# One stored transfer per graph, zeroing in larger transfers, and GpSimd's two indirect transfers set apart

## The chip, the core and the metric

The kernel runs on one core of one Trainium2 chip. The metric is the device time of one execution in microseconds. Before the change it is 1255.78 us, the median of three runs (1255.45 to 1257.47). The core has five engines with instruction streams of their own (TensorE, VectorE, ScalarE, GpSimd, SyncE) and 16 DMA engines. They meet through semaphores that the kernel sets and waits on by hand.

## What is computed

Four layers act on 64 graphs of 128 nodes with 256 features each; every layer adds its result to its input.

```
x = x + L0_gnn(layernorm(x))    # adj @ x, scores, softmax over the graph's nodes, times x @ Wv
x = x + L0_ffn(layernorm(x))    # 8 experts of 256x256, all computed, mixed by gate weights
x = x + L1_gnn(layernorm(x))    # three graph convolutions: adj @ h @ W + b, relu between them
x = x + L1_ffn(layernorm(x))    # 8 experts (256 -> 1024 -> 256, gelu); two per token, for the
                                # first 2048 tokens, which are the first 16 graphs
```

The last layer's tokens are routed. Their rows are scattered to a list sorted by expert, worked on in 23 tiles of 256 rows, and gathered back. (The reference shapes the routed lists for 2048 tokens; that is what the kernel's 16 graphs of routing stand for.)

## The kernel before

Every engine has a program written out by hand in `build`; the order on an engine is the order in which its function issues, and each engine steps through the graphs at its own pace behind its waits.

Phase 1 runs over the graphs once. For graph n, SyncE (`load1`, lines 362 to 368) loads x into one of four buffers `xa` and the adjacency into one of two buffers `adjin`. VectorE takes the statistics (`stats_first`, two graphs ahead), normalises (`norm_first`, one graph ahead) and forms the low half `xT_lo`. In its function `both` (line 1053) the dot product `dot(n-2)` stands behind `stats_first(n+2)`. TensorE turns x and the adjacency (`turn`) and then multiplies the graph before it (`products`, line 1390); these six 128x512 matmuls wait for the dot product of the graph two before (`w_dotted`). ScalarE evicts: the high half `xT_hi` (line 742), the turned adjacency into one of four buffers `adjT_st` (744), the masked adjacency (746), the aggregate (756), and the values into one of four buffers `v_st` (758). GpSimd computes the reciprocal deviation (334, 337) and, for graphs 10 to 25, the low half of a slice of the expert weights (584). ScalarE casts a slice of those weights at graphs 8 to 23 (769).

SyncE also stores both kept results to DRAM, for phase 2: `stash(g)` waits for `adjT_kept` and stores the turned adjacency (64 KB), then waits for `v_kept` and stores the values (128 KB). It stands right behind the loads of graph g+3, in the same queue. For graphs 2 to 47, `load_and_zero` then stores one block of 128 KB of zeros into `routed_x`; the scattered rows are written there later. So SyncE has five transfers for each of these graphs and four for each later one:

```
load1(g)                      # line 404: xa, adjin
stash(g.plus(-3))             # line 406: turned_adj, values
sp.dma_start(xg[...], zeros)  # line 411, to graph 47
```

Phase 2 steps through the graphs again, with the other layers pipelined over three steps. GpSimd's `step` (line 619) is: `add_b3`, `attend` (the sum x1 for two graphs ahead, line 608), in some steps `scatter` or `gather`, `split_agg(2, g-2)` (line 600), the reciprocal deviation of normalisation "c", `split_agg(1, g-1)` (line 600), and that of "d". `split_agg` makes `aT_lo` from ScalarE's `aT` (line 818), and TensorE's `support` of that layer waits for it. `scatter` copies a graph's two slot columns and issues two indirect transfers from GpSimd, one behind the other (line 644); it is in the 16 steps 3 to 18, for the graph three before. `gather` (line 654) does the same for reading; it is in every second step of the 32 steps 26 to 57. Between steps 21 and 22 the 23 expert tiles are worked on. VectorE's `merge` (line 1190) comes once in each step, so the starts of this line tell the steps' lengths.

Of the kernel before, what the change touches and what calls it, by code (L numbers as in the profile page):

```python
# [26 lines left out]
F32 = mybir.dt.float32  # L27
# [3 lines left out]
P = 128  # L31
# [61 lines left out]
def build(nc, x, adj, nodemask, Wqk, Wv, W_gate, b_gate, W_thr, b_thr, W_exp, b_exp,  # L93
          W1, b1, W2, b2, W3, b3, moe_weights, moe_indices, moe_w1, moe_w2, out):
    B, N, D = x.shape
# [17 lines left out]
    vd = nc.dram_tensor("values", [B, P, D], F32)  # L113
    td = nc.dram_tensor("turned_adj", [B, P, P], F32)

    ctx = ExitStack()
    with ctx:
        def sb(name, shape, dt=F32, stack=ctx):
            return stack.enter_context(nc.sbuf_tensor(name, shape, dt))
# [62 lines left out]
        v_st = [sb(f"v_st{i}", [P, D], F32, phase1) for i in range(4)]  # L182
        adjT_st = [sb(f"adjT_st{i}", [P, P], F32, phase1) for i in range(4)]
# [168 lines left out]
        def _(sp):  # L352
# [41 lines left out]

            def stash(g):
                sp.wait_ge(sem("adjT_kept"), g.n + 1)
                sp.dma_start(td[bass.ds(g.n, 1)].rearrange("o p d -> (o p) d"), adjT_st[g.slot][:, :]).then_inc(
                    sem(f"stashed{g.slot}"), 16)
                sp.wait_ge(sem("v_kept"), g.n + 1)
                sp.dma_start(vd[bass.ds(g.n, 1)].rearrange("o p d -> (o p) d"), v_st[g.slot][:, :]).then_inc(  # L400
                    sem(f"stashed{g.slot}"), 16)

            def load_and_stash(g):
                load1(g)
                if not isinstance(g.n, int) or g.n >= 3:
                    stash(g.plus(-3))

            def load_and_zero(g):

                load_and_stash(g)  # L410
                sp.dma_start(xg[bass.ds((g.n - 2) * P, P), :], zeros[:, :]).then_inc(sem("slots_zeroed"), 16)
# [6 lines left out]
            for n in range(B - 3, B):  # L418
                stash(Graph(n, n // 2, n % 2))
            for i in range(4):  # L420
                sp.wait_ge(sem(f"stashed{i}"), 32 * (B // 4))
            phase_end(sp, 2)

            def load2(g):
                wait_from(sp, sem("x1_ready"), g.n - 1)
                sp.dma_start(vin[g.par][:, :], vd[bass.ds(g.n, 1)].rearrange("o p d -> (o p) d")).then_inc(
                    sem(f"x_in{g.par}"), 16)
                sp.dma_start(xin[g.par][:, :], x[bass.ds(g.n, 1)].rearrange("o p d -> (o p) d")).then_inc(
                    sem(f"x_in{g.par}"), 16)

            def load_adj(g):
                wait_from(sp, sem("agg2_done"), g.n - 1)
                sp.dma_start(adjTs[g.par][:, :], td[bass.ds(g.n, 1)].rearrange("o p d -> (o p) d")).then_inc(
                    sem(f"adjT_in{g.par}"), 16)

            def store(g):
# [105 lines left out]
        def _(pool):  # L542
# [74 lines left out]


            def step(g, nx2=True, b1=True, b2=True, routed=None, rows=None, summed=None):
                if b1:  # L620
                    add_b3(g.plus(-1))
                if nx2:
                    attend(g.plus(2))
                if routed is not None:
                    scatter(routed)
                if summed is not None:
                    gather(summed)
                if b2:
                    split_agg(2, g.plus(-2))
                if nx2:  # L630
                    norm_rstd(pool, LNA, "c", g.n + 2)
                if rows is not None:
                    rstd_rows(rows)
                if b1:
                    split_agg(1, g.plus(-1))
                norm_rstd(pool, LNB, "d", g.n)

            def scatter(g):

                own_wait(pool, (sem("scattered"), g.n * (16 * TOP)))  # L640
                nc.gpsimd.tensor_copy(sidx[:, :], slot_i[:, bass.ds(g.n * TOP, TOP)]).then_inc(sem("sidx_ready"), 1)
                own_wait(pool, (sem("x3_ready"), g.n + 1), (sem("sidx_ready"), g.n + 1))
                for k in range(TOP):
                    nc.gpsimd.indirect_dma_start(
                        out=xg[:, :], out_offset=bass.IndirectOffsetOnAxis(ap=sidx[:, k:k + 1], axis=0),
                        in_=xo[g.par][:, :], in_offset=None).then_inc(sem("scattered"), 16)

            def gather(t):

                own_wait(pool, (sem("fy_in"), t * (16 * TOP)), (sem("f2"), t))  # L650
                nc.gpsimd.tensor_copy(fslot[:, :], slot_i[:, bass.ds(t * TOP, TOP)]).then_inc(sem("gidx_ready"), 1)
                own_wait(pool, (sem("gidx_ready"), t + 1))
                for k in range(TOP):
                    nc.gpsimd.indirect_dma_start(  # L654
                        out=fy[k][:, :], out_offset=None, in_=yg[:, :],
                        in_offset=bass.IndirectOffsetOnAxis(ap=fslot[:, k:k + 1], axis=0)).then_inc(sem("fy_in"), 16)

            def step_and_scatter(g):
                step(g, routed=g.plus(-3))
# [27 lines left out]
            pool.wait_ge(sem("slots_zeroed"), 16 * TILES * HALVES)  # L687
# [31 lines left out]
        def _(act):  # L719
# [19 lines left out]
            def first(g):  # L739
                act.wait_ge(sem("a_turned"), g.n + 1)  # L740
                wait_from(act, sem("qv_done"), g.n - 1)
                nc.scalar.copy(xT_hi[g.par][:, :], bank[g.par][:, 0:D]).then_inc(sem("a_hi"), 1)
                wait_from(act, sem(f"stashed{g.slot}"), g.quarter * 32)
                nc.scalar.copy(adjT_st[g.slot][:, :], bank[2 + g.par][:, 0:P]).then_inc(sem("adjT_kept"), 1)
# [8 lines left out]
            def second(g):  # L753
                act.wait_ge(sem("agg_done"), g.n + 1)
                wait_from(act, sem("w_dotted"), g.n - 1)
                nc.scalar.copy(agg_sb[g.par][:, :], bank[6 + g.par][:, 0:D]).then_inc(sem("agg_kept"), 1)
                act.wait_ge(sem("qv_done"), g.n + 1)
                nc.scalar.copy(v_st[g.slot][:, :], bank[4 + g.par][:, D:2 * D]).then_inc(sem("v_kept"), 1)

            def both(g):  # L760
                first(g)
# [886 lines left out]
```

## Time and profile before

| | us |
|---|---|
| median of three runs | 1255.78 |
| the profiled execution's own time | 1256.64 |
| its span in the trace | 1254.5 |
| phase 1, about | 0 to 233 |
| phase 2, steps 0 to 21 | 233 to 486 |
| the 23 expert tiles | 486 to 770 |
| phase 2, steps 22 to 63, and the end | 770 to 1254 |

| engine | busy us | share of the span |
|---|---|---|
| TensorE matmul | 1137.1 | 91% |
| VectorE | 907.0 | 72% |
| ScalarE | 577.7 | 46% |
| GpSimd | 627.0 | 50% |

The shares are means over stages that differ: TensorE is at nine tenths or more in most of the 40 slices from the seventh on, and at seven to eight tenths in phase 1. In the rows below an engine's name is followed by the line, the operation and its output and inputs; a bracket at the end tells how long the engine sat idle before it and what ended that. SPq is SyncE's queue of transfers. DMA instructions of GpSimd show the time in which it makes the descriptors, not the transfer.

### The profile page before, as it was taken

What the parts mean: (1) busy time and instruction counts of PE and PEld (TensorE: products, weight loads), DVE (VectorE), ACT (ScalarE), POOL (GpSimd) and SP (SyncE); (2) the same over time, 40 slices, a digit from 0 to 9 for tenths busy, and PEclk for the clock granted to TensorE, in tenths of its full rate; (3) what the DMA queues carried; (4) which work ended last, traced back from release to release, by engine and by line L of the source; (5) the groups of instructions that cost most, each with busy time, mean ns of one, the idle gap of its engine ahead of it and who ended that gap; (6) DMA issues with size and microseconds to landing.
All of it is one profiled execution on the core that took longest, in us unless ns stands there. A gap on an engine that the chain in (4) does not pass through costs nothing.

```text
span 1254.5 us, 28405 instructions
## 1 busy us (share of the span) xinstructions
PE 1137.1 (91%) x7123; PEld 978.9 (78%) x7123; DVE 907.0 (72%) x2584; ACT 577.7 (46%) x1571; POOL 627.0 (50%) x960
## 2 busy tenths in 40 slices
PE   3788788599999997999999999999999999999996
PEld 2455455487888877999999998888878888788885
DVE  6566555487778786577777775687887878878883
ACT  2555445233333335667676775333333333333332
POOL 3243222145556555677776764345454454555442
PEclk8999999799999998999999999999999999999998
DMA  5455544411122121666667663122121122212100
GB/s 156 151 163 163 159 155 135 151 33 61 65 69 69 62 91 44 203 210 209 218 207 229 202 222 108 39 65 69 61 77 59 60 65 69 69 61 70 54 21 20
DMA packets 139536, 137.84 MB, mean 110 GB/s; under 512 B 17164, under 2 KB 131304, under 8 KB 139496
## 3 DMA queue, kind: packets, MB, share of 16 engines
q1 hardware_dynamic: 136424, 129.00, 33.0%
q0 software_dynamic: 3072, 8.39, 1.9%
q8 instruction: 15, 0.25, 0.1%
q14 instruction: 25, 0.20, 0.1%
HBM read 98.02 MB, written 39.32 MB: 109 GB/s over the span
## 4 chain that ended last, share of the span: by engine, by line
PE 34%; issue 14%; DVE 8%; POOL 5%; ACT 2%; POOLq 1%; DVEq 1%; DMA 0%; ACTq 0%; SPq 0%
PE bank L88 10%; PE bank L90 9%; PE bank L89 9%; PE bank L1478 3%; DVE msplit L1286 2%; POOL aT_lo L600 1%; DVE msplit L1279 1%; POOL x L608 1%; POOL fy L654 1%; DVE statsb L324 1%; DVE x L1190 1%; ACT msplit L871 1%; PE bank L1543 0%; DMA wraw<-in_L_ffn_w_dram 0%; POOL rstdm L337 0%
## 5 line engine op out<-in xcount | busy, mean ns | idle before, releaser
L88 PE MATMUL bank<-wsplit,xT_lo 128*128 128x512 f32 x512 | 209.3, 409 | 1.6 <-ACT my L897 1.6
L89 PE MATMUL bank<-wsplit,xT_hi 128*128 128x512 f32 x512 | 203.1, 397 | 0.0
L90 PE MATMUL bank<-wsplit,xT_hi 128*128 128x512 f32 x512 | 202.8, 396 | 0.0
L600 POOL TENSOR_TENSOR aT_lo<-aT,aT_hi 128x256 fp32r<-128x256 f32 x128 | 95.7, 747 | 214.3 <-ACT aT L818 211.3
L813 ACT CAST aT_hi<-bank 128x256 fp32r<-128x256 f32 x192 | 71.6, 373 | 256.3 <-PE bank L1478 255.6
L669 POOL TENSOR_TENSOR h_lo<-hf,h_hi 128x512 fp32r<-128x512 f32 x92 | 159.4, 1761 | 35.7 <-ACT hf L892 35.5
L1181 DVE SCALAR_TENSOR_TENSOR even<-bank,gw,even 128x256 f32<-128x256 f32 x320 | 153.6, 480 | 9.5 <-PE bank L90 3.1
L88 PE MATMUL bank<-gnn_hi,aT_lo 128*128 128x256 f32 x384 | 112.9, 294 | 23.2 <-POOL aT_lo L600 23.1
L90 PEld LDWEIGHTS bank<-wsplit,xT_hi 128*128 128x128 f32 x512 | 96.5, 188 | 23.6
L88 PE MATMUL bank<-mT_hi,msplit 128*128 128x256 f32 x368 | 106.9, 291 | 6.5 <-issue 4.6
L90 PE MATMUL bank<-gnn_hi,aT_hi 128*128 128x256 f32 x384 | 108.8, 283 | 0.0
L89 PE MATMUL bank<-gnn_lo,aT_hi 128*128 128x256 f32 x384 | 108.7, 283 | 0.0
L334 POOL TENSOR_SCALAR veps<-mv 128x1 f32<-128x1 f32 x128 | 28.7, 224 | 157.1 <-DVE mv L328 150.2
L88 PE MATMUL bank<-msplit,h_lo 128*128 128x256 f32 x368 | 106.2, 289 | 0.4
L88 PEld LDWEIGHTS bank<-wsplit,xT_lo 128*128 128x128 f32 x512 | 97.6, 191 | 11.0 <-issue 1.8
L88 PEld LDWEIGHTS bank<-gnn_hi,aT_lo 128*128 128x128 f32 x384 | 73.0, 190 | 42.4 <-POOL aT_lo L600 38.1
L89 PE MATMUL bank<-mT_lo,msplit 128*128 128x256 f32 x368 | 105.7, 287 | 0.0
L90 PE MATMUL bank<-mT_hi,msplit 128*128 128x256 f32 x368 | 105.7, 287 | 0.0
L90 PE MATMUL bank<-msplit,h_hi 128*128 128x256 f32 x368 | 104.1, 283 | 0.0
L89 PE MATMUL bank<-msplit,h_hi 128*128 128x256 f32 x368 | 104.1, 283 | 0.0
L89 PEld LDWEIGHTS bank<-wsplit,xT_hi 128*128 128x128 f32 x512 | 97.2, 190 | 8.6
L824 ACT ACTIVATE hid<-bank 128x256 f32<-128x256 f32 x128 | 47.8, 373 | 120.1 <-PE bank L90 120.1
(193 smaller groups left out, 3220.0 us busy)
## 6 DMA issues: line engine op xcount, KB each, us to landing
wraw<-in_L_ffn_w_dram SPq DMA_DIRECT2D x46, 1024.0 KB, 5.3
xa<-in_x_dram SPq DMA_DIRECT2D x64, 128.0 KB, 2.1
values<-v_st SPq DMA_DIRECT2D x64, 128.0 KB, 1.7
vin<-values SPq DMA_DIRECT2D x64, 128.0 KB
xin<-in_x_dram SPq DMA_DIRECT2D x64, 128.0 KB
out_dram<-xo SPq DMA_DIRECT2D x64, 128.0 KB, 1.7
routed_x<-zeros SPq DMA_DIRECT2D x46, 128.0 KB, 1.7
mx<-routed_x SPq DMA_DIRECT2D x23, 256.0 KB, 2.7
```

What stands on the lines that cost most here:

```text
L88: pe.matmul(out, lhs_lo, rhs_hi, start=first, stop=False)
L89: pe.matmul(out, lhs_hi, rhs_lo, start=False, stop=False)
L90: return pe.matmul(out, lhs_hi, rhs_hi, start=False, stop=last)
L324: nc.vector.bn_stats(st[:, :], src).then_inc(step, 1)
L334: nc.gpsimd.tensor_scalar(veps[:, :], mean_var[:, 1:2], EPS, None, ALU.add).then_inc(sem(name + "_veps"), 1)
L600: nc.gpsimd.tensor_tensor(aT_lo[l][:, :], aT[l][:, :], aT_hi[l][:, :].bitcast(F32), ALU.subtract).then_inc(sem(f"aT{l}_split"), 1)
L669: nc.gpsimd.tensor_tensor(h_lo[g.par][:, q * 512:(q + 1) * 512], hf[q][:, :], h_hi[g.par][:, q * 512:(q + 1) * 512].bitcast(F32), ALU.subt ...
L813: high = nc.scalar.copy(aT_hi[l][:, :], bank[7][:, 0:D])
L824: nc.scalar.activation(hid[l][:, :], bank[SUPPORT_BANK[l]][:, 0:D], ACT.Relu).then_inc(sem(f"hid{l}_ready"), 1)
L1181: nc.vector.scalar_tensor_tensor(out=dst[:, :], in0=bank[EXPERT_BANK[c]][:, h * D:(h + 1) * D], scalar=gw[g.par][:, e:e + 1], in1=start[:, ...
L1286: last = nc.vector.tensor_tensor(msplit[:, lo:lo + HW // 2], wraw[:, HW + q * HW // 2:HW + (q + 1) * HW // 2], msplit[:, lo - HW:lo - HW / ...
L1478: last = nc.tensor.matmul(bank[7][:, c * P:(c + 1) * P], src[:, c * P:(c + 1) * P], adjTs[g.par][:, :], start=True, stop=True)
```

## The change

In phase 1 the values and the turned adjacency go to one buffer `st` (128 x 384) and from there to one DRAM tensor `kept`, in one transfer of 192 KB; it now stands behind the loads of graph g+4 instead of g+3. ScalarE's waits on the buffers count accordingly. The zeros leave in 23 transfers of 256 KB, at every second graph, instead of 46 of 128 KB. In phase 2 the slot copies move to the head of GpSimd's step, the first indirect transfer stays ahead of `split_agg(2)`, and the second moves behind the reciprocal of "c", ahead of `split_agg(1)`.

```diff
 def stash(g):
     sp.wait_ge(sem("adjT_kept"), g.n + 1)
-    sp.dma_start(td[bass.ds(g.n, 1)]..., adjT_st[g.slot][:, :]).then_inc(sem(f"stashed{g.slot}"), 16)
     sp.wait_ge(sem("v_kept"), g.n + 1)
-    sp.dma_start(vd[bass.ds(g.n, 1)]..., v_st[g.slot][:, :]).then_inc(sem(f"stashed{g.slot}"), 16)
+    sp.dma_start(kept[bass.ds(g.n, 1)]..., st[g.slot][:, :]).then_inc(sem(f"stashed{g.slot}"), 16)
 def load_and_stash(g):
     load1(g)
-    if not isinstance(g.n, int) or g.n >= 3:
-        stash(g.plus(-3))
+    if not isinstance(g.n, int) or g.n >= 4:
+        stash(g.plus(-4))
 def load_and_zero(g):
     load_and_stash(g)
-    sp.dma_start(xg[bass.ds((g.n - 2) * P, P), :], zeros[:, :])...
+    if g.par == 0:
+        sp.dma_start(xg[bass.ds((g.half - 1) * SLOTS, SLOTS), :]..., zeros broadcast to [P, HALVES, D])...
...
 # ScalarE, phase 1
-wait_from(act, sem(f"stashed{g.slot}"), g.quarter * 32)
-nc.scalar.copy(adjT_st[g.slot][:, :], bank[2 + g.par][:, 0:P])...
+wait_from(act, sem(f"stashed{g.slot}"), g.quarter * 16)
+nc.scalar.copy(st[g.slot][:, D:D + P], bank[2 + g.par][:, 0:P])...
...
 # GpSimd, phase 2
 def step(g, ..., routed=None, rows=None, summed=None):
+    if routed is not None: slots_out(routed)
+    if summed is not None: slots_in(summed)
     if b1: add_b3(g.plus(-1))
     if nx2: attend(g.plus(2))
-    if routed is not None: scatter(routed)
-    if summed is not None: gather(summed)
+    if routed is not None: scatter(routed, 0)
+    if summed is not None: gather(summed, 0)
     if b2: split_agg(2, g.plus(-2))
     if nx2: norm_rstd(pool, LNA, "c", g.n + 2)
     if rows is not None: rstd_rows(rows)
+    if routed is not None: scatter(routed, 1)
+    if summed is not None: gather(summed, 1)
     if b1: split_agg(1, g.plus(-1))
     norm_rstd(pool, LNB, "d", g.n)
```

`slots_out` and `slots_in` hold the wait for the last transfers and the slot copy; `scatter(g, k)` and `gather(t, k)` hold the remaining waits and the k-th indirect transfer. The wait for the zeros counts 23 transfers instead of 46, and phase 2 reads values and adjacency from the two parts of `kept`.

## Rows read from the trace of the kernel before

**Rows 1.** Three windows of phase 1, line 742 alone: window and length, ScalarE busy and count, clock, DMA
```profile
53.90:110.60 56.70, 6.70 (x18) 1.00 0.52 162
110.60:181.90 71.30, 8.19 (x22) 1.00 0.52 160
181.90:225.20 43.30, 5.58 (x15) 1.00 0.43 132
```
**Rows 2.** Waits, 110.7 to 182: engine, line, releaser: us in total, times, longest
```profile
DVE stats L324 <- DMA xa<-in_x_dram: 19.1, 22, 1.4
```
**Rows 3.** The waits from 182 to 225.3
```profile
DVE stats L324 <- DMA xa<-in_x_dram: 7.9, 7, 1.2
```
**Rows 4.** The waits from 53.9 to 110.6
```profile
DVE stats L324 <- DMA xa<-in_x_dram: 7.5, 12, 1.0
```
**Rows 5.** Timeline while zeroing: start, us, engine, instruction, idle before and its releaser
```profile
97.26 0.37 ACT L758 COPY v_st<-bank 128x256 f32<-128x256 f32 x1 [1.36 <-PE bank L90]
...
97.66 0.36 SPq L400 DMA_DIRECT2D values<-v_st  x1
...
98.21 0.33 SPq L411 DMA_DIRECT2D routed_x<-zeros  x1
...
99.13 0.35 SPq L364 DMA_DIRECT2D xa<-in_x_dram  x1
...
101.17 0.43 DVE L324 BATCH_NORM_STATS2 stats<-xa 128x6 f32<-128x256 f32 x1 [1.03 <-DMA xa<-in_x_dram]
...
103.75 0.37 ACT L758 COPY v_st<-bank 128x256 f32<-128x256 f32 x1 [1.36 <-PE bank L90]
```
**Rows 6.** Timeline behind the zeroing, VectorE in a graph without a late load
```profile
180.81 0.41 DVE L344 TENSOR_SCALAR xn<-xa,mv,rstd 128x256 f32<-128x256 f32 x1 [0.54 <-POOL rstd L337]
...
183.10 0.41 DVE L344 TENSOR_SCALAR xn<-xa,mv,rstd 128x256 f32<-128x256 f32 x1
```
**Rows 7.** Line 364 (128 KB load of xa), 110 to 182: issue to landing
```profile
DMA to landing us min/median/max: 2.0/2.1/2.2
```
**Rows 8.** The page's DMA issues: count, KB each, median us to landing
```profile
values<-v_st SPq DMA_DIRECT2D x64, 128.0 KB, 1.7
```
**Rows 9.** Line 451 (256 KB load of mx), 500 to 760: issue to landing
```profile
DMA to landing us min/median/max: 2.6/2.7/3.9
```
**Rows 10.** Windows of phase 2, line 1190 alone, cut from merge to merge; columns as before
```profile
329.35:440.90 111.55, 4.25 (x10) 1.00 0.19 65
864.80:1152.15 287.35, 10.98 (x26) 1.00 0.21 65
1184.15:1214.75 30.60, 1.28 (x3) 1.00 0.09 28
```
**Rows 11.** Timeline of a scatter step
```profile
381.08 1.11 POOL L644 DMA_INDIRECT routed_x<-xo,sidx  x1 [0.84 <-issue]
...
384.28 0.39 PE L88 MATMUL bank<-gnn_hi,aT_lo 128*128 128x256 f32 x1 [0.58 <-POOL aT_lo L600]
```
**Rows 12.** Timeline of a step with a gather
```profile
918.32 0.39 PE L88 MATMUL bank<-gnn_hi,aT_lo 128*128 128x256 f32 x1 [0.68 <-POOL aT_lo L600]
```
**Rows 13.** Timeline of a step without indirect transfers
```profile
1186.76 0.28 PE L88 MATMUL bank<-gnn_hi,aT_lo 128*128 128x256 f32 x1
...
1188.07 0.73 POOL L614 TENSOR_TENSOR x2b<-x,b_all 128x256 f32<-128x256 f32 x1 [1.00 <-DVE xo L1207]
...
1191.72 0.73 POOL L600 TENSOR_TENSOR aT_lo<-aT,aT_hi 128x256 fp32r<-128x256 f32 x1 [2.22 <-ACT aT L818]
...
1192.78 0.28 PE L88 MATMUL bank<-gnn_hi,aT_lo 128*128 128x256 f32 x1
...
1195.56 0.74 POOL L600 TENSOR_TENSOR aT_lo<-aT,aT_hi 128x256 fp32r<-128x256 f32 x1 [2.25 <-ACT aT L818]
```
**Rows 14.** Line 644 (scatter), 300 to 420: issue to landing
```profile
DMA to landing us min/median/max: 2.4/2.5/2.9
```
**Rows 15.** Timeline, the first indirect transfer of the run
```profile
280.67 1.25 POOL L644 DMA_INDIRECT routed_x<-xo,sidx  x1 [0.97 <-issue]
```

More of the change, by code:

```diff
@@ L112, in build @@
     yg = nc.dram_tensor("routed_y", [TILES * SLOTS, D], F32)
-    vd = nc.dram_tensor("values", [B, P, D], F32)
-    td = nc.dram_tensor("turned_adj", [B, P, P], F32)
+    kept = nc.dram_tensor("kept", [B, P, D + P], F32)
     ctx = ExitStack()
@@ L181, in build @@
         xa = [sb(f"xa{i}", [P, D], F32, phase1) for i in range(4)]
-        v_st = [sb(f"v_st{i}", [P, D], F32, phase1) for i in range(4)]
-        adjT_st = [sb(f"adjT_st{i}", [P, P], F32, phase1) for i in range(4)]
+        st = [sb(f"st{i}", [P, D + P], F32, phase1) for i in range(4)]
         phase1.close()
@@ L396, in stash @@
                 sp.wait_ge(sem("adjT_kept"), g.n + 1)
-                sp.dma_start(td[bass.ds(g.n, 1)].rearrange("o p d -> (o p) d"), adjT_st[g.slot][:, :]).then_inc(
-                    sem(f"stashed{g.slot}"), 16)
                 sp.wait_ge(sem("v_kept"), g.n + 1)
-                sp.dma_start(vd[bass.ds(g.n, 1)].rearrange("o p d -> (o p) d"), v_st[g.slot][:, :]).then_inc(
+                sp.dma_start(kept[bass.ds(g.n, 1)].rearrange("o p d -> (o p) d"), st[g.slot][:, :]).then_inc(
                     sem(f"stashed{g.slot}"), 16)
@@ L417, in _ @@
             fours_of_graphs(sp, load_and_stash, zeroed_by, B)
-            for n in range(B - 3, B):
+            for n in range(B - 4, B):
                 stash(Graph(n, n // 2, n % 2))
             for i in range(4):
-                sp.wait_ge(sem(f"stashed{i}"), 32 * (B // 4))
+                sp.wait_ge(sem(f"stashed{i}"), 16 * (B // 4))
             phase_end(sp, 2)
@@ L619, in step @@
             def step(g, nx2=True, b1=True, b2=True, routed=None, rows=None, summed=None):
+                if routed is not None:
+                    slots_out(routed)
+                if summed is not None:
+                    slots_in(summed)
                 if b1:
@@ L624, in step @@
                 if routed is not None:
-                    scatter(routed)
+                    scatter(routed, 0)
                 if summed is not None:
-                    gather(summed)
+                    gather(summed, 0)
                 if b2:
@@ L633, in step @@
                     rstd_rows(rows)
+                if routed is not None:
+                    scatter(routed, 1)
+                if summed is not None:
+                    gather(summed, 1)
                 if b1:
@@ L636, in step, with slots_out, scatter, slots_in @@
                 norm_rstd(pool, LNB, "d", g.n)
-            def scatter(g):
+            def slots_out(g):
                 own_wait(pool, (sem("scattered"), g.n * (16 * TOP)))
                 nc.gpsimd.tensor_copy(sidx[:, :], slot_i[:, bass.ds(g.n * TOP, TOP)]).then_inc(sem("sidx_ready"), 1)
+            def scatter(g, k):
                 own_wait(pool, (sem("x3_ready"), g.n + 1), (sem("sidx_ready"), g.n + 1))
[L643 to L648, printed above, removed]
+                nc.gpsimd.indirect_dma_start(
+                    out=xg[:, :], out_offset=bass.IndirectOffsetOnAxis(ap=sidx[:, k:k + 1], axis=0),
+                    in_=xo[g.par][:, :], in_offset=None).then_inc(sem("scattered"), 16)
+            def slots_in(t):
                 own_wait(pool, (sem("fy_in"), t * (16 * TOP)), (sem("f2"), t))
                 nc.gpsimd.tensor_copy(fslot[:, :], slot_i[:, bass.ds(t * TOP, TOP)]).then_inc(sem("gidx_ready"), 1)
+            def gather(t, k):
                 own_wait(pool, (sem("gidx_ready"), t + 1))
[L653 to L656, printed above, removed]
+                nc.gpsimd.indirect_dma_start(
+                    out=fy[k][:, :], out_offset=None, in_=yg[:, :],
+                    in_offset=bass.IndirectOffsetOnAxis(ap=fslot[:, k:k + 1], axis=0)).then_inc(sem("fy_in"), 16)
             def step_and_scatter(g):
@@ L686, in _ @@
             step(Graph(2, 1, 0))
-            pool.wait_ge(sem("slots_zeroed"), 16 * TILES * HALVES)
+            pool.wait_ge(sem("slots_zeroed"), 16 * TILES)
             step_and_scatter(Graph(3, 1, 1))
@@ L742, in first @@
                 nc.scalar.copy(xT_hi[g.par][:, :], bank[g.par][:, 0:D]).then_inc(sem("a_hi"), 1)
-                wait_from(act, sem(f"stashed{g.slot}"), g.quarter * 32)
-                nc.scalar.copy(adjT_st[g.slot][:, :], bank[2 + g.par][:, 0:P]).then_inc(sem("adjT_kept"), 1)
+                wait_from(act, sem(f"stashed{g.slot}"), g.quarter * 16)
+                nc.scalar.copy(st[g.slot][:, D:D + P], bank[2 + g.par][:, 0:P]).then_inc(sem("adjT_kept"), 1)
                 wait_from(act, sem("agg_done"), g.n - 1)
@@ L757, in second @@
                 act.wait_ge(sem("qv_done"), g.n + 1)
-                nc.scalar.copy(v_st[g.slot][:, :], bank[4 + g.par][:, D:2 * D]).then_inc(sem("v_kept"), 1)
+                nc.scalar.copy(st[g.slot][:, 0:D], bank[4 + g.par][:, D:2 * D]).then_inc(sem("v_kept"), 1)
             def both(g):
```

8 lines of the change are left out of this document (5 added, 3 removed).

## The prediction, made blind

> **What bounds the kernel now.** I read the table of busy time first, then phase 1 by windows and waits, then single steps of phase 2 in the timeline. TensorE is busy 91% of the span, but the change touches two places where it is not.
>
> In phase 1 the copy of `xT_hi` comes once per graph, so windows cut at that line give the pace: 18 graphs in 56.70 us (3.15 each, while the expert weights are split), 22 in 71.30 (3.24 each), and 15 in 43.30 (2.89 each, zeroing over) [rows 1]. No engine fills such a period. The waits say why: in the middle stretch VectorE's statistics wait 19.1 us for the load of xa, at all 22 graphs [rows 2], and the dot product, which TensorE needs, stands behind these statistics. The same wait is 7.9 us in the last stretch and 7.5 in the first [rows 3, 4].
>
> The load is late because of what is ahead of it in SyncE's queue. The timeline closes the circle: ScalarE copies the values of graph k at 97.26, SyncE had waited for it and issues their store at 97.66, the zeros at 98.21, the load of xa for graph k+4 at 99.13; it lands at 101.17, 1.03 us after VectorE was ready; behind the statistics come the dot product of graph k and TensorE's matmuls of graph k+2, and ScalarE copies the values of graph k+2 at 103.75 [rows 5]. That is 6.49 us for two graphs, which is the measured pace (2 x 3.24 = 6.48). The circle sets it.
>
> In phase 2 I cut windows at the merges: ten steps with a scatter take 111.55 us (11.16 each), 26 steps with a gather in every second 287.35 (22.10 a pair), three plain ones 30.60 (10.20 each) [rows 10]. In the scatter step TensorE waits 0.58 us for `aT_lo` of layer 2, which GpSimd makes only after both indirect transfers [rows 11]; with a gather it is 0.68 [rows 12].
>
> **Phase 1, part by part.** *Removed:* one issue in SyncE's queue per graph, and half a zeroing issue. Neighbouring issues are 0.55 us apart (97.66 to 98.21) [rows 5], so five per graph (2.75 us) become three and a half (1.93). SyncE is no longer near the bound.
>
> *Moved:* the store of graph k now stands behind the loads of k+4, so the load behind it is that of xa for k+5. Its statistics precede the dot product of k+1, and the circle closes on the values of k+3. It is as long as before: 6.49 us, where two issues (store, zeros) lie in it, as at every second graph now. I add 0.6 for the larger zeros ahead: a load of 256 KB lands in 2.7 us, one of 128 KB in 2.1 [rows 9, 7]. Then it is 7.1 us for three graphs, 2.4 each, instead of 3.24.
>
> *New bound.* With no late load, VectorE and GpSimd go round in 2.29 us (normalisation to normalisation, 180.81 to 183.10) [rows 6]. Taking each stretch without its wait for the load gives (71.3 - 19.1)/22 = 2.37, (43.3 - 7.9)/15 = 2.36 and (56.7 - 7.5)/18 = 2.73 us [rows 1 to 4]; in the last the weights' split stands beside. There is one more chain. The adjacency load of graph n waits until graph n-2 is turned; behind it come the store, at even n the zeros, and xa of n+1: 3 issues x 0.55 = 1.65, landing 2.1 [rows 7], plus up to 0.6 behind the zeros, so 4.35 us after the turning. VectorE wants it about 2 periods less 0.5 later (one pass over xn before the turning), so the period must be 2.4 there. For the middle stretch I take 2.45, and the others as computed.
>
> Sum: 22 x 2.45 = 53.9, down 17.4; 15 x 2.36 = 35.4, down 7.9; 18 x 2.75 = 49.5, down 7.2. Together -32.5 us. Ends: -17 if half of the 34.5 us of waits stays; -37 if 37 graphs run at 2.29 (down 30) and the weights' stretch loses its whole wait (down 7.5).
>
> *Waits added:* ScalarE's copy of the turned adjacency waits for a buffer whose store now stands behind this graph's own loads. Store n-4 is issued 0.55 us after the adjacency load, which follows the turning of n-2. With 1.7 us to land for 128 KB [rows 8] and some 0.3 for 64 KB more, it is done about 2.6 us after that turning; the copy is due two periods later (4.7). Nothing; it would cost if the store took 2 us longer, and what is queued behind it on ScalarE is the masked adjacency, for which TensorE waits. Reading `kept` in phase 2 has rows as long as before: nothing. One more store stays for the end of phase 1, beside the softmax chain: between 0 and 0.6 us (one issue); I take 0.
>
> **Phase 2, part by part.** *The holes.* In a plain step GpSimd is idle 1.00 us ahead of `x2b`, 2.22 ahead of the first `aT_lo` and 2.25 ahead of the second [rows 13]. Before, both indirect transfers stood in the first of the two long holes, and the first alone, with the gap ahead of it, takes 0.84 + 1.11 = 1.95 us [rows 11]. Now each long hole gets one. I take 1.95 for each, under 2.22 and 2.25. The slowest in the trace is 0.97 + 1.25 = 2.22 [rows 15]. The slot copy goes into the hole of 1.00. Its wait is for the second transfer of the step before: that starts some 1.3 us ahead of the end of the long hole (1195.56 - 2.25 + 0.84 = 1194.15) and lands at most 2.9 later [rows 14], at 1197.05. GpSimd comes to the slot copy at 1188.07 - 1.00 + 10.20 = 1197.27 and has the microsecond left. Hidden; bounds 0 to 0.2 per step.
>
> *What becomes late next.* `aT_lo` of layer 2 is ready at 1191.72 + 0.73 = 1192.45, and TensorE uses it at 1192.78 [rows 13]: 0.33 to spare. So a scatter step becomes a plain one: 11.16 - 10.20 = 0.96, times 16 = 15.4 us. In a gather pair the same wait goes, 0.1 longer, which I price as the scatter's, 0.95; the rest of 22.10 - 20.40 = 1.70 is VectorE's two weighted sums, which stay. 16 x 0.95 = 15.2. Together -30.6 us. Should the sums be hidden too, it is 16 x 0.75 = 12 more; they were not touched, so I leave that out. Ends: -15 if the second place costs half of it back; -32 at the top. SyncE's load of the first tile's rows waits for the last scatter, which comes about 3 us later, some 12 us ahead of its use: nothing, or at worst what SyncE's next adjacency load has no room for, below 1 us.
>
> **The sum** is -63.1 us. Against the profiled execution's 1256.64 (span 1254.5) that gives 1193.5; the median of the runs is 0.9 lower, 1192.7. I forecast 1193 us. The clock of TensorE stands at 1.00 (2.4 GHz) in all the stretches used [rows 1], so no term is at the lower level.
>
> **A page against the trace.** The load of xa lands in 2.0 to 2.2 us at 160 GB/s [rows 7, 1]. At 2.45 us a graph the same 512 KB per graph make 214 GB/s. In the expert tiles a load of 256 KB took up to 3.9 us, with 2.7 as the median [rows 9].
>
> The Trainium skill ("DMA: Bandwidth & Descriptors", Latency and other measured facts) states that HBM's access latency is 0.2 us on average and 2 us at high load. An estimate by that page would add up to 1.8 us to each load.
>
> **The rivals.**
> 1. *Loads get slower with the denser traffic.* If xa lands in 3.9 instead of 2.1, the circle of three graphs is 6.5 + 1.8 = 8.3, 2.77 each; with some queueing 2.8 in the middle stretch (down 9.7), 2.9 in the weights' stretch (4.5), 2.4 in the last (7). Then phase 1 gives -21 and the whole 1204. For it: the 3.9 above. Against: the median 2.7 there is what 256 KB cost.
> 2. *GpSimd's second place costs.* If the second transfer overruns its hole and `split_agg(1)` and "d" come late, half of phase 2's gain stays: -15.5 - 32.5 gives 1208. Against: 1.95 is under 2.25, and TensorE's matmul on it comes at 1186.76 + 10.20 = 1196.96, 0.66 us after its end at 1196.30 [rows 13]. Both rivals together: -36.5, 1219.
> 3. *Slower.* The same place, with a large price. GpSimd's hole and TensorE's slack are 2.25 + 0.66 = 2.9 us [rows 13]. If an indirect transfer there needs more, each of 32 steps loses the excess. It eats the 63.1 us from an excess of 2.0, that is from 4.9 us a transfer. At 5.4 us: 32 x 2.5 = 80, a time of 1273. The trace's slowest is 2.22, so this is unlikely.
> 4. *Nothing moves,* since another wait takes the place of each: 1255. Against: GpSimd's holes and the circle of 2.29 us are seen [rows 13, 6].
>
> **Chances.** The forecast (1182 to 1200) 0.57; rival 1 0.17; rival 2 0.12; both 0.06; rival 4 0.03; rival 3 0.03; faster than 1182 0.02. The range for 8 in 10 reaches from 1181 to 1213. What a measurement can tell from no change is about 0.2%, 2.5 us. Faster 0.95, the same 0.02, slower 0.03.
>
> **What the profile would show.** Right: the wait of the statistics for xa nearly gone, `xT_hi` 2.3 to 2.5 us apart after graph 26, steps of 10.1 to 10.2 us with a scatter and pairs of 21.1 with a gather, no wait of TensorE for line 600, and GpSimd's two indirect transfers some 3.5 us apart. Wrong: loads of xa that land in 3 us or more; ScalarE waiting at the turned adjacency for a store; GpSimd idle at the slot copy for the scatter before; layer 1's matmuls waiting for `aT_lo`.

## The result, and the profile after

The changed kernel takes 1187.71 us, the median of four runs (1186.65 to 1188.33), against 1255.62 us for the kernel before on the same chip (1253.93 to 1257.47). The ratio is 0.9458, with a 95% interval of 0.9442 to 0.9474: 67.9 us less. The forecast was 1193, in a range from 1181 to 1213. The profiled execution took 1186.65 us, with a span of 1184.5; the span before was 1254.5, so the trace has 70.0 us less. It is accounted for as follows, with the copy of `xT_hi` (now line 753) as the mark in phase 1 and the merge (now line 1201) in phase 2.

| stretch | before us | after us | difference | forecast |
|---|---|---|---|---|
| start to the copy for graph 8 | 53.9 | 49.2 | -4.7 | none |
| graphs 8 to 26 (weights split) | 56.70 | 48.15 | -8.6 | -7.2 |
| graphs 26 to 48 | 71.30 | 52.75 | -18.5 | -17.4 |
| graphs 48 to 63 | 43.30 | 34.15 | -9.2 | -7.9 |
| graph 63 to the first merge | 30.1 | 29.4 | -0.7 | none |
| merges 0 to 21, with 16 scatter steps | 230.6 | 216.8 | -13.8 | -15.4 |
| merges 21 to 22, the expert tiles | 298.8 | 297.3 | -1.5 | none |
| merges 22 to 63, with 16 gather pairs | 449.2 | 434.1 | -15.1 | -15.2 |
| behind the last merge | 20.4 | 22.5 | +2.1 | none |

The table of busy time, from the page of the changed kernel, has about the same work on every engine in a shorter span:

```profile
PE 1119.9 (95%) x7123; PEld 983.4 (83%) x7123; DVE 899.8 (76%) x2584; ACT 574.4 (48%) x1571; POOL 634.9 (54%) x960
```

**Phase 1.** The windows of the changed kernel, cut at the same graphs as [rows 1], with the same columns:

```profile
49.20:97.35 48.15, 6.70 (x18) 1.00 0.59 189
97.35:150.10 52.75, 8.19 (x22) 1.00 0.67 214
150.10:184.25 34.15, 5.58 (x15) 1.00 0.52 167
```

That is 2.67, 2.40 and 2.28 us per graph, against 3.15, 3.24 and 2.89. The waits of the middle stretch (in all, times, longest) name what is left:

```profile
POOL veps L332 <- DVE mv L326: 33.7, 22, 1.9
ACT st L769 <- PE bank L90: 18.8, 22, 1.1
DVE xn L342 <- POOL rstd L335: 7.5, 17, 0.5
...
DVE stats L322 <- DMA xa<-in_x_dram: 1.3, 5, 0.4
```

The statistics' wait for xa was 19.1 us at 22 graphs [rows 2] and is 1.3 at five. VectorE now waits for GpSimd's reciprocal deviation instead, as it does in the ring of [rows 6]. The timeline shows the queue at work (columns as in [rows 5]):

```profile
120.71 0.37 ACT L769 COPY st<-bank 128x256 f32<-128x256 f32 x1 [0.78 <-PE bank L90]
...
121.36 0.33 SPq L365 DMA_DIRECT2D adjin<-in_adj_dram  x1
...
122.04 0.36 SPq L396 DMA_DIRECT2D kept<-st  x1
...
122.60 0.40 SPq L408 DMA_DIRECT2D routed_x<-zeros  x1
...
123.19 0.35 SPq L362 DMA_DIRECT2D xa<-in_x_dram  x1
...
123.77 0.35 SPq L365 DMA_DIRECT2D adjin<-in_adj_dram  x1
...
125.62 0.43 DVE L322 BATCH_NORM_STATS2 stats<-xa 128x6 f32<-128x256 f32 x1 [0.35 <-DMA xa<-in_x_dram]
```

ScalarE's copy of the values at 120.71 no longer releases their store at once: the adjacency load stands ahead, and when the store is issued at 122.04 its data have been ready for about 1 us. The load of xa at 123.19 (for the graph five behind the stored one) is used at 125.62, 0.35 us after VectorE was ready, where it had been 1.03. The landing of line 362 (the load of xa) from 97 to 150 us:

```profile
DMA to landing us min/median/max: 1.9/2.2/2.4
```

At 214 GB/s the median rose by 0.1 us from the 2.1 at 160 GB/s [rows 7, 1]. The page's DMA issues (count, KB each, median us to landing) have the two larger transfers:

```profile
kept<-st SPq DMA_DIRECT2D x64, 192.0 KB, 1.9
...
routed_x<-zeros SPq DMA_DIRECT2D x23, 256.0 KB, 2.2
```

**Phase 2.** The windows from merge to merge, which answer to [rows 10]:

```profile
283.80:386.55 102.75, 4.25 (x10) 1.00 0.21 70
806.10:1081.05 274.95, 10.98 (x26) 1.00 0.22 68
1112.00:1142.60 30.60, 1.27 (x3) 1.00 0.09 28
```

A scatter step takes 10.27 us (11.16 before), a pair with a gather 21.15 (22.10), a plain step 10.20 as before. GpSimd in a scatter step:

```profile
317.58 0.17 POOL L648 COPY sidx<-slot_i 128x2 int32 x1
...
320.32 1.11 POOL L653 DMA_INDIRECT routed_x<-xo,sidx  x1 [0.17 <-issue]
...
322.33 0.73 POOL L599 TENSOR_TENSOR aT_lo<-aT,aT_hi 128x256 fp32r<-128x256 f32 x1 [0.90 <-ACT aT L829]
...
324.12 1.09 POOL L653 DMA_INDIRECT routed_x<-xo,sidx  x1 [0.20 <-issue]
```

The first transfer takes 0.17 + 1.11 = 1.28 us instead of 0.84 + 1.11 [rows 11], and behind it GpSimd is still idle for 0.90 us before ScalarE's `aT` is there: room that a longer gap ahead of the transfer could have used. The page's group of TensorE's matmuls on `aT_lo` says of the whole run that the wait is gone: 1.5 us of idle time put down to line 599 now, 23.1 to line 600 before.

```profile
L88 PE MATMUL bank<-gnn_hi,aT_lo 128*128 128x256 f32 x384 | 110.5, 288 | 1.6 <-POOL aT_lo L599 1.5
```

### The profile page after: what moved, and what is told of

It reads as the page before. It is cut to its first block, busy times and chain, and to the rows that moved or that the text cites. A ratio compares the mean times of both kernels' runs of the same rounds, so it can differ in the third digit from the quotient of the medians.

```text
span 1184.5 us, 28326 instructions
## 1 busy us (share of the span) xinstructions
PE 1119.9 (95%) x7123; PEld 983.4 (83%) x7123; DVE 899.8 (76%) x2584; ACT 574.4 (48%) x1571; POOL 634.9 (54%) x960
## 4 chain that ended last, share of the span: by engine, by line
PE 74%; DVE 10%; issue 8%; POOL 3%; ACT 2%; DMA 1%; DVEq 1%; SPq 0%; POOLq 0%; ACTq 0%
PE bank L88 20%; PE bank L89 19%; PE bank L90 19%; PE bank L1489 6%; PE bank L1404 2%; DVE msplit L1297 2%; PE bank L1506 2%; DVE msplit L1290 1%; PE bank L1390 1%; PE bank L1471 1%; PE bank L1444 1%; DVE xn L342 1%; DVE even L1192 1%; POOL rstd L335 1%; PE bank L1433 1%
## 5 line engine op out<-in xcount | busy, mean ns | idle before, releaser
L88 PE MATMUL bank<-gnn_hi,aT_lo 128*128 128x256 f32 x384 | 110.5, 288 | 1.6 <-POOL aT_lo L599 1.5
L1489 PEld LDWEIGHTS bank<-adjTs,hid 128*128 128x128 f32 x512 | 77.5, 193 | 13.3 <-issue 1.2
```

The lines of the kernel that those rows point to most:

```text
L88: pe.matmul(out, lhs_lo, rhs_hi, start=first, stop=False)
L1489: last = nc.tensor.matmul(bank[7][:, c * P:(c + 1) * P], src[:, c * P:(c + 1) * P], adjTs[g.par][:, :], start=True, stop=True)
```

## The experiments

The theory: phase 1 gains because the store left the circle of store, load of xa, statistics, dot product and values; its place behind g+4 does it, and fewer issues in SyncE's queue matter only once the place is changed. Phase 2 gains because each of GpSimd's two long holes gets one indirect transfer. The rivals: the gain of phase 1 comes from having fewer transfers, wherever they stand; the gain of phase 2 comes from the slot copy's earlier place, not from the split. Each ratio is against the kernel before on the same chip; paces are for the three stretches of phase 1, as above.

**Each half alone.** First the changed kernel with GpSimd's old step, in which `scatter` is the slot copy and both transfers (the gather likewise):

```diff
 def step(g, ...):
-    if routed is not None: slots_out(routed)
     ...
-    if routed is not None: scatter(routed, 0)
+    if routed is not None: scatter(routed)
     ...
-    if routed is not None: scatter(routed, 1)
     if b1: split_agg(1, g.plus(-1))
```

> The changed kernel with GpSimd's phase 2 step put back. My theory (two independent parts): phase 1 keeps the 41 us that the trace of the changed kernel shows between the starts, phase 2 has its scatter steps of 11.16 us and gather pairs of 22.10 back: 1255.6 - 42 = about 1214 us, ratio 0.967. Rival (the parts help each other, for instance by later or earlier DMA traffic): more than 3 us away from that.

Measured: 1214.43 us, ratio 0.9675 (0.9657 to 0.9693); phase 1 at 2.68, 2.40 and 2.28, the scatter step 11.14, the gather pair 22.09. Then the reverse, the kernel before with only GpSimd's new step:

> The kernel before with only GpSimd's phase 2 step changed. My theory: phase 1 as before (3.24 us a graph while zeroing), scatter steps of 10.27 us, gather pairs of 21.14: 14 + 15 = 29 us off, 1226.5 us, ratio 0.977. Rival: the parts overlap, and this alone gives under 25 or over 33 us.

Measured: 1229.76 us, ratio 0.9794 (0.9778 to 0.9810); phase 1 at 3.16, 3.24 and 2.87, the scatter step 10.26, the pair 21.15. From 1256.08 us, the kernel before on the same chip, the halves bring 41.7 and 26.3 us, together 68.0, and the whole brought 67.9. They add up: neither half uses what the other gives. GpSimd's half was expected at 29 us and brought 26.3. Its trace does have 29.0 us less between the merges (216.8 for merges 0 to 21 and 434.1 for 22 to 63); 1.6 us of this are lost again behind the last merge, which is taken up below.

**The place of the store.** The changed kernel with the one merged transfer and the large zeros, but the store behind the loads of g+3:

```diff
-    if not isinstance(g.n, int) or g.n >= 4:
-        stash(g.plus(-4))
+    if not isinstance(g.n, int) or g.n >= 3:
+        stash(g.plus(-3))
```

> The changed kernel with the one merged store back behind the loads of graph g+3 (was g+4); 192 KB stores and 256 KB zeros stay. My theory: the circle values - store - (zeros) - load of xa - statistics - dot product - values again closes over two graphs instead of three, whatever the number of issues, so the pace goes back to 3.2 to 3.4 us a graph while zeroing and 2.9 behind it: 1188 + 33 to 43 = 1221 to 1231 us. Rival (fewer issues in SyncE's queue are what brought it): 2.4 to 2.6 us a graph stay, 1188 to 1193 us.

Measured: 1233.51 us, ratio 0.9815 (0.9799 to 0.9832), paces 3.36, 3.42 and 2.97. The middle window, and the circle in the timeline of this kernel:

```profile
113.30:188.49 75.19, 8.19 (x22) 0.95 0.47 151
```

```profile
130.13 0.37 ACT L769 COPY st<-bank 128x256 f32<-128x256 f32 x1 [1.35 <-PE bank L90]
...
130.72 0.36 SPq L396 DMA_DIRECT2D kept<-st  x1
...
131.30 0.41 SPq L408 DMA_DIRECT2D routed_x<-zeros  x1
...
131.90 0.35 SPq L362 DMA_DIRECT2D xa<-in_x_dram  x1
...
134.28 0.43 DVE L322 BATCH_NORM_STATS2 stats<-xa 128x6 f32<-128x256 f32 x1 [2.09 <-DMA xa<-in_x_dram]
...
136.85 0.37 ACT L769 COPY st<-bank 128x256 f32<-128x256 f32 x1 [1.41 <-PE bank L90]
```

It is the circle of [rows 5] again, 6.72 us from values to values. With fewer transfers and the old place phase 1 is no faster than before, and the whole is 3.8 us slower than the kernel that has GpSimd's new step alone. The rival, that fewer transfers are enough, falls. How much slower the merged transfers make the old place is less sure. TensorE's granted clock was 0.95 in this window: it is at 0.76 from 141 to 148 us and from 176 to 183, where two graphs take 7.8 to 8.2 us. In the steps from 116 to 140 us, at a clock of 1.00, two graphs take 6.58 to 6.72, against 6.31 to 6.67 in the kernel before. So some of the difference is the circle's and some the clock's; how the 3.8 us divide is not shown.

Now the reverse: the kernel before with the new place and GpSimd's new step, but two stores and small zeros as before:

> The changed GpSimd step, and in phase 1 nothing but the place: two stores per graph (64 and 128 KB) and 128 KB of zeros per graph as before, but behind the loads of g+4. My theory: the circle is open, and SyncE's issues are the bound while zeroing: five at 0.55 us plus the loop, 2.85 us a graph there instead of 2.40, and 2.3 behind it: 1188 + 10 (22 graphs) + 3 (18 graphs) = 1201 us. Rival (the number of issues sets the pace, not the place): 3.2 us a graph as before, 1225 us or more.

Measured: 1204.35 us, ratio 0.9588 (0.9572 to 0.9604), paces 2.82, 2.87 and 2.37; the time is 3 us above the expectation. From the kernel with GpSimd's step alone (1229.76, on the same chip) the place by itself brings 25.4 us. And what stops it is now SyncE's queue, whose issues in this kernel follow each other without a wait:

```profile
132.80 0.33 SPq L411 DMA_DIRECT2D routed_x<-zeros  x1
...
133.33 0.35 SPq L364 DMA_DIRECT2D xa<-in_x_dram  x1
...
133.87 0.35 SPq L367 DMA_DIRECT2D adjin<-in_adj_dram  x1
...
134.41 0.36 SPq L397 DMA_DIRECT2D turned_adj<-adjT_st  x1
...
134.96 0.36 SPq L400 DMA_DIRECT2D values<-v_st  x1
...
135.51 0.33 SPq L411 DMA_DIRECT2D routed_x<-zeros  x1
```

Five issues take 135.51 - 132.80 = 2.71 us. Once in four graphs, which is what one turn of SyncE's loop covers, there are 0.93 us instead of 0.53 between the zeros and the load of xa (the next time at 136.44); so the pace over the whole window is 2.87. VectorE still waits for xa at 21 of the 22 graphs:

```profile
DVE stats L324 <- DMA xa<-in_x_dram: 11.0, 21, 0.9
```

**What fewer issues bring, at the new place.** Two kernels stand between that one and the changed kernel. The changed kernel with two stores again (4.5 issues a graph):

```diff
 sp.wait_ge(sem("adjT_kept"), g.n + 1)
+sp.dma_start(td[bass.ds(g.n, 1)]..., adjT_st[g.slot][:, :])...
 sp.wait_ge(sem("v_kept"), g.n + 1)
-sp.dma_start(kept[bass.ds(g.n, 1)]..., st[g.slot][:, :])...
+sp.dma_start(vd[bass.ds(g.n, 1)]..., v_st[g.slot][:, :])...
```

> The changed kernel, but with two stores per graph (64 KB of turned adjacency, 128 KB of values) behind the loads of g+4; zeros in 256 KB as in the changed kernel. My theory (behind g+4 the number of issues is the bound only while it exceeds what VectorE and GpSimd need): 4.5 issues at 0.55 us plus the loop give 2.57 to 2.6 us a graph while zeroing (2.40 changed), 2.37 behind it as with the two stores of the run before: 22 x 0.18 + 15 x 0.10 = 5.5 us more, 1193 us. Rival (one large transfer moves data faster, and that counts): 2.8 us a graph or more, 1200 us.

Measured: 1196.36 us, ratio 0.9529 (0.9513 to 0.9544), paces 2.73, 2.63 and 2.37. That is 3 us above the expectation, which had no term for the weights' stretch and the start. And the changed kernel with zeros of 128 KB at every graph (4 issues):

```diff
-if g.par == 0:
-    sp.dma_start(xg[bass.ds((g.half - 1) * SLOTS, SLOTS), :]..., zeros broadcast...)...
+sp.dma_start(xg[bass.ds((g.n - 2) * P, P), :], zeros[:, :])...
```

> The changed kernel, but with a 128 KB transfer of zeros at every graph instead of 256 KB at every second. My theory: four issues, 2.2 us plus the loop, stay under the 2.40 us of VectorE and GpSimd, so nothing is lost: 1187 to 1189 us. Rival (each issue counts): 0.27 us a graph over 40 graphs, 1198 us.

Measured: 1189.18 us, ratio 0.9476 (0.9460 to 0.9492), paces 2.67, 2.43 and 2.27. While zeroing, the pace of the middle stretch against the issues per graph is: 5 issues 2.87, 4.5 issues 2.63, 4 issues 2.43, 3.5 issues 2.40. Down to four, half an issue less is worth 0.24 and 0.20 us a graph, close to half of the 0.55 between neighbours; the last half brings 0.03. That is no more than the middle stretch differs between kernels with the very same phase 1 (2.40 to 2.43 in this document's runs), so it can't be told from nothing. By the waits, VectorE and GpSimd are the bound by then. So the larger zeros are worth next to nothing beside the merged store: the intervals of the two ratios (0.9442 to 0.9474 and 0.9460 to 0.9492) overlap.

**Where phase 2's gain comes from.** The changed kernel with the slot copy at the head of the step, but both indirect transfers together ahead of `split_agg(2)`:

```diff
     if routed is not None:
         scatter(routed, 0)
+        scatter(routed, 1)
     ...
-    if routed is not None:
-        scatter(routed, 1)
```

> The changed kernel with the slot copy at the head of GpSimd's step, but both indirect transfers together ahead of split_agg(2), where they were. The changed trace shows a gap of only 0.17 us ahead of a transfer whose slots are ready. So both take 0.17 + 1.11 + 0.30 + 0.96 = 2.54 us from a hole of 2.22 with 0.33 to spare behind it. My theory: 0 to 0.1 us a step lost, 1188 to 1191 us, so that the place of the slot copy alone brings nearly all of phase 2's gain. Rival (only the setting apart brings it): TensorE's wait of 0.6 us comes back, steps of 10.9 us and more, 1207 to 1217 us.

Measured: 1192.03 us, ratio 0.9500 (0.9484 to 0.9516), the scatter step 10.37, the pair 21.30. Its window of ten scatter steps, and GpSimd in one of them:

```profile
285.48:389.15 103.67, 4.26 (x10) 1.00 0.21 70
```

```profile
322.35 1.11 POOL L651 DMA_INDIRECT routed_x<-xo,sidx  x1 [0.16 <-issue]
...
323.77 0.96 POOL L651 DMA_INDIRECT routed_x<-xo,sidx  x1 [0.30 <-issue]
...
324.75 0.74 POOL L599 TENSOR_TENSOR aT_lo<-aT,aT_hi 128x256 fp32r<-128x256 f32 x1
```

And the other one: the transfers apart, the slot copy right ahead of the first, as it was (the gather likewise):

```diff
 def step(g, ...):
-    if routed is not None: slots_out(routed)
     if b1: add_b3(g.plus(-1))
     if nx2: attend(g.plus(2))
     if routed is not None:
+        slots_out(routed)
         scatter(routed, 0)
```

> The changed kernel with the two indirect transfers set apart, but the slot copy right ahead of the first, where it was. My theory: the first takes 0.84 + 1.11 = 1.95 us of its hole of 2.22, as I had priced it blind, and nothing is lost: 10.2 to 10.3 us a scatter step, 21.1 a pair, 1187 to 1189 us. Rival (it needs the slot copy ahead too): over 10.4 us a step, 1192 us or more.

Measured: 1188.11 us, ratio 0.9471 (0.9455 to 0.9487), the scatter step 10.26, the pair 21.14. The window, and the first transfer:

```profile
285.69:388.32 102.63, 4.25 (x10) 1.00 0.21 70
```

```profile
322.93 1.11 POOL L651 DMA_INDIRECT routed_x<-xo,sidx  x1 [0.81 <-issue]
```

With the split alone nothing is lost; with the slot copy's place alone 0.10 us a scatter step and 0.15 a pair are. But the slot copy's place alone is almost enough too: it saves 11.16 - 10.37 = 0.79 of the 0.89 us. Both edits cure the same thing, the late `aT_lo` of layer 2: the split takes a whole transfer (0.96 to 1.1 us) out of the first hole, the slot copy's place takes some 0.65 us of idle time (0.81 to 0.16). So neither theory is right alone; what the split adds to the slot copy's place is 0.1 us a step, and what the slot copy's place adds to the split is nothing.

**The weighted sums in a gather pair.** The forecast put the rest of the pair (21.15 - 20.40 = 0.75 us) down to VectorE's two weighted sums. The changed kernel with these sums over 8 of 256 columns, so that the other 248 columns of the routed result are left out:

```diff
-scalar_tensor_tensor(out=facc[:, :], in0=fy[0][:, :], ..., in1=fx[:, :], ...)
+scalar_tensor_tensor(out=facc[:, 0:8], in0=fy[0][:, 0:8], ..., in1=fx[:, 0:8], ...)
 ...
-scalar_tensor_tensor(out=fo[:, :], in0=fy[1][:, :], ..., in1=facc[:, :], ...)
+scalar_tensor_tensor(out=fo[:, 0:8], in0=fy[1][:, 0:8], ..., in1=facc[:, 0:8], ...)
```

> The changed kernel in which VectorE's two weighted sums of the last layer take 8 of 256 columns, so 248 columns of the routed result are left out; every wait and transfer stays. My theory of the rest of a gather pair (21.15 us against 2 x 10.18 = 20.36): it is the time of these sums ahead of the merge. So the pair falls to 20.4 to 20.6 us: 16 x 0.65 = 10 us less, 1177 us. Rival (it is what the gather's transfers or GpSimd's step cost): the pair stays above 21.0, 1186 us or more.

Measured: 1179.97 us, ratio 0.9384 (0.9367 to 0.9401), the pair 20.63 (26 steps in 268.22 us). Of the 0.75 us 0.52 go, 70% of them, and the time is 3 us above the expectation; what the narrow sums still cost can't be told from the other 0.23.

If the sums cost 0.5 us on the path, another place might hide them. The changed kernel with both behind the statistics of "b":

```diff
-    add_first(summed)
     combine(g, 3)
-    add_second(summed)
     merge(g)
     stats_b(g)
+    add_first(summed)
+    add_second(summed)
```

> The changed kernel with both weighted sums moved behind the statistics of the step's end (they stood ahead of and inside combine 3 and the merge); nothing is left out. VectorE is idle 0.5 to 0.9 us there, waiting for the next experts. If the sums cost by making the merge and the reciprocal of 'd' late, the pair falls by 0.3 to 0.7 us: 1177 to 1183 us. If VectorE's total is what counts in the pair, it stays: 1186 to 1189 us. A slower result is possible where the sums delay the next step's normalisation of 'c': 1190 us.

Measured: 1195.73 us, ratio 0.9507 (0.9487 to 0.9526), the pair 21.63: 0.48 slower. The first expectation missed; the slower outcome that it named came, and somewhat worse. The waits of this kernel from 806 to 1080 have a row that is new among its large ones:

```profile
PE bank L1488 <- DVE xn L342: 6.2, 13, 0.5
```

TensorE waits 0.5 us in each of the 13 pairs for a normalisation that now stands behind the sums. The sums are hidden at neither place, and of the two the old one is the better.

**The weights' stretch.** At 2.67 us a graph it is the slowest of phase 1, and in the changed kernel VectorE's normalisation takes twice as long there. The group of these passes in that window (busy us, mean ns of one, idle before them and its releaser):

```profile
L342 DVE TENSOR_SCALAR xn<-xa,mv,rstd 128x256 f32<-128x256 f32 x18 | 13.9, 773 | 5.5 <-POOL rstd L335 5.0
```

GpSimd's slice of the weights (0.74 us) runs beside it, since it stands right behind the reciprocal deviation that releases it. I put the slice ahead:

```diff
-norm_rstd(pool, LNA, "a", n)
 ...
 nc.gpsimd.tensor_tensor(wsplit..., wraw..., ...)...
+norm_rstd(pool, LNA, "a", n)
```

> The changed kernel with GpSimd's split of the expert weights ahead of the reciprocal deviation of phase 1 instead of behind it (graphs 10 to 25). In the trace VectorE's normalisation takes 0.82 us beside GpSimd's split and 0.41 us otherwise, and the pace there is 2.67 us a graph against 2.40 later. My theory: the two passes get in each other's way, and the split fits in GpSimd's wait for the statistics, so the pace falls towards 2.45: 16 x 0.2 = 3 us less, 1184 to 1185 us. Rival (the 2.67 is ScalarE's and GpSimd's extra work, wherever it stands): 1187 to 1189 us, or more if the split makes the reciprocal late.

Measured: 1189.92 us, ratio 0.9473 (0.9456 to 0.9491), paces 2.75, 2.45 and 2.27. The pass is down to half, as expected, but the stretch, which should have become faster, is slower (kernels with the old order have 2.67 to 2.71 there). The group and the waits of this kernel:

```profile
L342 DVE TENSOR_SCALAR xn<-xa,mv,rstd 128x256 f32<-128x256 f32 x18 | 7.4, 412 | 13.0 <-POOL rstd L335 12.9
```

```profile
POOL wsplit L582 <- ACT wsplit L780: 21.9, 16, 3.6
DVE xn L342 <- POOL rstd L335: 12.9, 16, 1.2
```

GpSimd now waits for ScalarE's cast of the weights at 16 graphs, with the reciprocal deviation queued behind that wait, and VectorE's wait for it rises from 5.0 to 12.9 us. What the faster pass gave (13.9 - 7.4 = 6.5 us) the wait took (7.9). The rival came true: a split ahead makes the reciprocal late.

Last, both rearrangements together:

> The changes of the two runs before together. The two lie in different phases, so their gains should add: 1188 less the sum of both differences, about 1176 to 1180 us if both theories hold. More than 1.5 us away from the sum would mean that they touch each other.

Measured: 1195.91 us, ratio 0.9515 (0.9499 to 0.9531), paces 2.75, 2.42 and 2.27, the pair 21.63. The two losses add, as far as can be told: against the changed kernel's 0.9458 they are 0.0049 and 0.0015 of the time before, which gives 0.9522, 0.9 us above the measured. So the two changes don't touch each other, within the 1.5 us that the expectation set. No version tried here beats the changed kernel except the one that leaves a part of the sums out.

## What held of the forecast, and what did not

**The circle** was the bound of phase 1, and the store's place opened it. This is shown from both sides: the new transfers at the old place bring nothing (3.42 in the middle), the old transfers at the new place bring 25.4 us.

**The paces** were forecast as 2.75, 2.45 and 2.36, and are 2.67, 2.40 and 2.28. The third chain of the forecast (2.4 in the middle stretch) gave the right number, though by luck as far as the trace shows, as it is not seen that this chain holds: VectorE waits for xa at 5 of 22 graphs, 1.3 us in all, and for GpSimd's reciprocal deviation at 17. What makes the middle stretch 0.12 us a graph slower than the last stays open. In the last stretch the ring of 2.29 us [rows 6] is what remains, which I had used only as the far end.

**The term that was mis-sized** is phase 1 as a whole: -32.5 us forecast, with -37 as its far end, and -41.7 measured, up to the first merge. 4.7 us of the missing 9.2 lie ahead of graph 8, where the forecast had no term. The circle was at work there too: the waits from 28 us to the copy for graph 8 (at 53.9 and 49.2), of the kernel before and of the changed one, are

```profile
DVE stats L324 <- DMA xa<-in_x_dram: 6.2, 6, 2.2
```

```profile
DVE stats L322 <- DMA xa<-in_x_dram: 0.8, 1, 0.8
```

3.8 us (8.55 + 18.55 + 9.15 - 32.5) come from the paces, each slightly better than forecast. The last 0.7 lie between graph 63 and the first merge, a stretch that takes 29.4 to 30.6 us in the fourteen kernels of this document, whatever was changed. I had cut my windows at graph 8, because the steady pattern begins there, and priced only what lay inside them.

**The added waits** cost nothing, as forecast: the one store of 192 KB lands in 1.9 us (I had reckoned with 2.0), and ScalarE has no wait for a buffer of `st` among its large ones.

**Fewer issues.** The forecast had SyncE's queue at 2.75 us for five issues and "no longer near the bound" at 1.93. The kernels with five and four and a half issues bear it out, a little higher: 2.87 and 2.63 us, with the loop's turn in them. The merged store is therefore a needed part, but the second one; the zeros' size is no part at all.

**GpSimd's transfers** were mis-sized: 1.95 us each forecast, 1.28 measured, since the gap ahead of the first (0.84) was not its own but that of the slot copy right ahead, as the split-only kernel shows (0.81 with the copy there). Nothing came of it, because the holes are wider than either. The reason given for the gain, one transfer to each hole, was one of two that suffice: the split alone and the slot copy's place alone bring 0.90 and 0.79 us a scatter step.

**The steps**: -13.8 for the scatter, -15.1 for the gather, against -15.4 and -15.2. A scatter step is 10.27 us, not quite the plain 10.20; the pair is 21.15, where 22.10 - 0.95 = 21.15 had been forecast. GpSimd's two transfers are 3.80 us apart (320.32 and 324.12), not 3.5. That the sums make the rest of the pair is confirmed for 0.52 of 0.75 us.

**Behind the last merge** 2.1 us were lost, with no term for it in the forecast. The windows of both kernels there, with the columns length, busy us and count of TensorE matmul, weight load, VectorE, ScalarE and GpSimd, clock, DMA share and GB/s, the kernel before first:

```profile
1234.10:1254.50 20.40, 9.82 (x54) 8.08 (x52) 3.03 (x8) 4.11 (x12) 4.38 (x7) 0.79 0.06 19
```

```profile
1162.00:1184.50 22.50, 12.23 (x53) 10.14 (x52) 3.01 (x8) 4.11 (x12) 4.37 (x7) 0.59 0.05 17
```

TensorE's same work takes 12.23 instead of 9.82 us, at a granted clock of 0.59 instead of 0.79: the clock was at the lower level (1.2 GHz) for more of the stretch. The experiments show which half of the change this belongs to. The stretch behind the last merge takes 20.4 and 19.6 us in the two kernels with GpSimd's old step (clock 0.79 and 0.82), 21.9 to 22.6 in the ten with a new step and the sums in their old place (0.59 to 0.66), whatever their phase 1, and 20.9 in the two with late sums (0.73 and 0.74). So the loss goes with phase 2's faster steps: between merges 22 and 63 TensorE is busy 430.0 of 434.1 us in the changed kernel, 434.2 of 449.2 in the one before, and 431.2 of 441.4 with late sums. Why the clock falls earlier behind them stays open.

The expert tiles' 1.5 us are no gain of the change: the same tiles take 297.0 to 299.3 us in the fourteen kernels, 299.2 with phase 1's half of the change alone and 298.4 with GpSimd's.

**The sum** was closer than its terms. The trace has 70.0 us less where 63.1 had been forecast. Phase 1 gave 9.2 more and the tiles 1.5; the steps gave 1.7 less (28.9 against 30.6), and the end lost 2.1. That the last two offset a third of the rest was luck.

**The rivals.** Slower loads with the denser traffic: the median rose by 0.1 us, not by 1.8, and no load took more than 2.4. The Trainium skill ("DMA: Bandwidth & Descriptors", Latency and other measured facts) states 2 us of access latency for HBM at high load against 0.2 on average; at the 214 GB/s of this kernel the trace shows nothing of that. GpSimd's second place: 0.20 us of gap and 1.09 of transfer in a hole of over two microseconds, no cost. The slower rival needed 4.9 us for a transfer. And a pace at which nothing moves was nowhere to be seen.

## What to carry to other kernels

Where a load comes late, follow its queue back to what it stood behind: a store that waits for fresh results holds every later load, and it closes a circle, and the time of one round is shared by as many graphs as it spans (two here, three with the store one graph later). Move the store behind loads that don't need its result first; only then count issues, since merging transfers inside the circle brought nothing (the kernel was 3.8 us slower, in part by the clock), while outside it the same merging brought some 16 us (0.9588 - 0.9458 of 1256). And price a change where it acts, from the first graph on, not only in the stretches where the pattern is steady.

## What the runs showed of the hardware

- **The gap ahead of an indirect transfer** depends on what stands ahead of it. With the slot copy right ahead it is 0.81 to 0.85 us (0.92 to 0.97 for the first scatter and the first gather); with the copy one or more operations earlier 0.15 to 0.22; with another indirect transfer right ahead 0.30 to 0.31. The transfer itself occupies GpSimd for 0.94 to 1.12 us (1.25 for the first of the run).
- **VectorE beside GpSimd.** In the changed kernel the normalisation's pass takes 0.41 us alone and 0.82 where GpSimd's slice of the weights starts 0.07 us ahead of it (77.39 and 77.46) and takes 0.74; it ends 0.15 us after the slice, and so do all 16 such passes, within 0.01 us. The Trainium skill ("SBUF — State Buffer", Who interferes with whom) describes an exclusive lock on a pair of ports that GpSimd shares with VectorE in its two-port modes: the one that comes second is blocked until the first is done. The trace agrees in part: the pass ends right behind the slice, but the 0.15 us left to it there are less than the 0.41 that it takes alone, so it wasn't held up for the whole of its work. Which mode the pass runs in, no row shows.
- **SyncE's issues** that wait for nothing are 0.53 to 0.55 us apart in phase 1's loop, for 64 and 128 KB alike, and 0.56 to 0.60 around the larger ones; five per graph are a bound of 2.7 us there, 2.87 with the loop's turn. It is not the least that the queue can do: in phase 2 the changed kernel issues the loads of `vin` and `xin` at 207.41 and 207.78, 0.37 us apart.
- **Landing times** barely react to traffic here: loads of 128 KB take 2.1 us at 160 GB/s and 2.2 at 214. Size counts: stores of 256 KB of zeros land in 2.2 us, those of 128 KB in the kernel before in 1.7; loads of 256 KB in the expert tiles took 2.7 [rows 9].
